# Graph layers on one core: next rows made in place, and far rows gathered in other places of the order

## The chip, the cores and the metric

The kernel runs on one core of a Trainium2 chip. The metric is the device time of one launch in microseconds, the median of several runs. The engines are TensorE (PE in the profile), VectorE (DVE), ScalarE (ACT), GpSimd (POOL) and SyncE (SP). SP and ACT issue plain DMAs, POOL issues the gathers (indirect DMAs, one row of a table for each of 128 partitions).

## The reference

Three graph layers over N = 50,000 nodes and E = 50,000 edges (the edges are sorted by dst), rows of D = 64 floats, hidden size 256, then a residual and a norm:

```python
xi = x[dst]
xj = x[src]
m = jnp.concatenate([xi, xj - xi], axis=-1)
h = jax.nn.relu(m @ w1 + bb1) @ w2 + bb2
agg = jax.ops.segment_sum(h, dst, num_segments=N)
cnt = jax.ops.segment_sum(jnp.ones((dst.shape[0],), h.dtype), dst, num_segments=N)
return agg / jnp.maximum(cnt, 1.0)[:, None]
...
x = _layernorm(x + _L0_gnn_ref(x, edge_index, ...), axis=-1)
```

Between layers a relu follows. Only nodes that are the dst of some edge have a row other than zero after a layer.

## The kernel before, in words

Edges are worked on in NG = 98 groups of 512 (T = 4 tiles of 128), rows in a padded count R = 50,176 = 128 x 392 (PER = 392 rows a partition). Every layer turns a group's rows (PE, L813), multiplies twice (L874, L841), sums runs of equal dst by a scan on DVE (L1377, L1394) and stores the rows of the group (ACT's queue, L1051).

**Preparation.** ACT loads all of x into the arena (L920), where each row has W = 65 words: 64 of x and, in the last, its place (the edge row that holds its sum, found by one-hot counting on DVE, ACT and PE up to about 150 us). When the places are read back (place_n, L935), ACT fills them in piece by piece and stores the seven pieces as node_table (L954 to L960). Meanwhile POOL gathers the far rows x[src] of the first EARLY = 36 groups straight from x (gather_sources, L640), without their places; SP stores each of them to xj_rows (finish_job, L487). The missing places of these 36 groups are looked up by matmul: a one-hot of the row (DVE makes it for the first LOOK_FIRST = 12 groups, L1281, ACT for the later ones, L978 and L981), PE's look (L781) and DVE's select (L1268).

**Next rows.** Layer 0 needs x[dst] of two edges for each pair of neighbouring edges. One gather fetches both: row dst of a table next_rows and the row behind it. next_rows[r] is x[r] if node r has an edge, else next_rows[r + 1], so that the row behind is the next dst that occurs. It is made backwards, in NEXT_CHUNKS = 28 chunks of two rows of each of SEGS = 7 segments of 56 rows. The row after each segment is fetched by seven gathers (L701). A chunk is loaded from x to the tile early (load_ahead, L937), DVE shows its mask in PSUM and copies twice under it (make_ahead, L1249), and ACT's queue stores it (store_ahead, L943). DVE and ACT do one chunk with each looked-up group (look_and_ring, hot_and_turn), and the last four chunks behind the last group.

**Order on POOL.** The order of its gathers is written out by hand (L698 to L710): the 36 groups from x; the seven after-rows; the wait for node_table (L704); the far groups 36 to BEFORE = 60 from node_table (gather_job, L630); the wait for the stored next rows (L708); then gather_round (L648), which gathers the pairs of eight groups a round and, between them, three far groups (late_places), four in the first FULLER = 2 rounds. SP stands on the other side of these (load_round, L512): it loads the pair indices and the far rows of a group when the slot four groups back is turned, stores each far group to xj_rows and loads the next job's index. At a round's start it waits until the far groups of slots 0 to 2 of the round before are stored. ACT copies a group's pair rows into place (L1010) and DVE chooses among them (choose, L1306).

Layers 1 and 2 gather the rows of the layer before, four gathers a group (L626), and the norm gathers pairs again (L685).

```python
wait_alone(pool, pair_idx_loaded[s], 16 * (use + 1))
for a in range(T // 2):
    pool.indirect_dma_start(
        out=paired_rows[s][:, 2 * a:2 * a + 2, :].rearrange("p a d -> p (a d)"), out_offset=None, in_=row_and_next,
        in_offset=bass.IndirectOffsetOnAxis(ap=pair_idx[s][:, 2 * a:2 * a + 1], axis=0))\
        .then_inc(paired[s], 16)
```

Of the kernel before, what the change touches and what calls it, by code (L numbers as in the profile page):

```python
# [44 lines left out]
P = 128  # L45
# [6 lines left out]
T = 4  # L52
# [14 lines left out]
RUN = 7  # L67
# [4 lines left out]
BEFORE = 60  # L72
FULLER = 2
HALF = PER // 2
LOOK_FIRST = 12
# [3 lines left out]
NEXT_CHUNKS = SEG // NEXT  # L79
STORE_LAG = 2 * SLOTS + 3  # L80
# [16 lines left out]
def program(nc, x, src, dst, dst_next, dst_prev, dst_line, dst_line_back, w1, b1, w2, b2, out):  # L97
    ctx = ExitStack()
    with ctx:
# [19 lines left out]
        next_rows = nc.dram_tensor("next_rows", [R, D], F32).ap()  # L119
        row_and_next = bass.AP(next_rows.tensor, 0, [[1, R * D], [1, 1]])  # L120
# [45 lines left out]
        node_rows = arena[:, :].rearrange("p (j w) -> p j w", w=W)  # L166
        same_run = carve(R // 4).bitcast(U8)
# [7 lines left out]
        early = sb("early", [P, SLOTS * SEGS * NEXT * D])  # L175
# [5 lines left out]
        ahead = early[:, :].rearrange("p (k s r d) -> p k s r d", k=SLOTS, s=SEGS, d=D)  # L181
# [51 lines left out]
        paired_rows = [sb(f"paired_rows{k}", [P, T, D]) for k in range(SLOTS)]  # L233
# [82 lines left out]
        node_stored = sem("node_stored")  # L316
# [9 lines left out]
        ahead_loaded = sems("ahead_loaded", SLOTS)  # L326
        ahead_step = sem("ahead_step")
        ahead_made = sem("ahead_made")
        ahead_stored = sems("ahead_stored", SLOTS)
# [124 lines left out]
        assert SLOTS == 4  # L454
# [22 lines left out]
        def _(sp):  # L477
# [124 lines left out]
        def _(pool):  # L602
# [95 lines left out]
            over_groups(pool, gather_sources, size=JOB_SLOTS, count=EARLY)  # L698
# [5 lines left out]
            pool.wait_ge(node_stored, 16 * PIECES)  # L704
# [3 lines left out]
            for j in range(SLOTS):  # L708
                pool.wait_ge(ahead_stored[j], 16 * sum(1 for c in range(NEXT_CHUNKS) if c % SLOTS == j))
# [171 lines left out]
        def _(act):  # L881
# [55 lines left out]
            def load_ahead(c, k):  # L937

                at = bass.ds(SEG - (c + 1) * NEXT, NEXT)
                act.dma_start(ahead[:, k, :, :, :], by_part(x).rearrange("p (s r) d -> p s r d", s=SEGS)[:, :, at, :])\  # L940
                    .then_inc(ahead_loaded[k], 16)

            def store_ahead(c, k):  # L943

                at = bass.ds(SEG - (c + 1) * NEXT, NEXT)
                act.dma_start(by_part(next_rows).rearrange("p (s r) d -> p s r d", s=SEGS)[:, :, at, :],
                              ahead[:, k, :, :, :]).then_inc(ahead_stored[k], 16)

            for k in range(SLOTS - 1):
                load_ahead(k, k)  # L950
            for a in range(PIECES):
                act.wait_ge(x_in_arena[a], 16)
            for a in range(PIECES):
                act.activation(piece_of(node_rows)[:, a, :, :, D].bitcast(I32),  # L954
                               place_n[:, :].rearrange("p (c a r) -> p a c r", a=PIECES, r=RUN)[:, a, :, :], ACT.Copy)\
                    .then_inc(node_filled, 1)
                act.wait_ge(node_filled, a + 1)
                act.dma_start(piece_of(by_part(node_table))[:, a, :, :, :].rearrange("p c r w -> p c (r w)"),  # L958
                              piece_of(node_rows)[:, a, :, :, :].rearrange("p c r w -> p c (r w)"))\
                    .then_inc(node_stored, 16)  # L960

            def turn_ahead(i, k):
                c, s, u = i * SLOTS + k, slot_of(k, 1), slot_uses(i, k, 1)
                wait_alone(act, ahead_made, c + 1)
                store_ahead(c, k)
                if not isinstance(c, int) or c + SLOTS - 1 < NEXT_CHUNKS:
                    if isinstance(i, int):
                        wait(act, ahead_stored[s], 16 * (u + 1))
                    else:
                        wait_alone(act, ahead_stored[s], 16 * (u + 1))  # L970
                    load_ahead(c + SLOTS - 1, s)

            def later_hot(i, k):
                g = i * SLOTS + k
                act.wait_ge(hi_spread, g + 1)
                wait_alone(act, row_found, (g - 1) * T)
# [7 lines left out]
            def hot_and_turn(i, k):  # L984
                later_hot(i + LOOK_FIRST // SLOTS, k)
                turn_ahead(i, k)

            over_groups(act, hot_and_turn, count=EARLY - LOOK_FIRST, peel=0)
            for c in range(EARLY - LOOK_FIRST, NEXT_CHUNKS):
                turn_ahead(c // SLOTS, c % SLOTS)  # L990
            act.wait_ge(node_stored, 16 * PIECES)
            act.wait_ge(line_stored, 32)
            act.wait_ge(paired[0], 16 * (T // 2))
            act.activation(near_half(0, 0), paired_rows[0][:, :, :], ACT.Copy).then_inc(copied, 1)

            for l in range(L):
                at = l * NG

                def stages(i, k):
# [7 lines left out]
                    if l == 0 and exists(n + 1):  # L1007
                        s_next, use = (k + 1) % SLOTS, i + (k + 1) // SLOTS
                        act.wait_ge(paired[s_next], 16 * (T // 2) * (use + 1))
                        act.activation(near_half(0, s_next), paired_rows[s_next][:, :, :], ACT.Copy).then_inc(copied, 1)  # L1010
# [74 lines left out]
        def _(dve):  # L1085
# [22 lines left out]
            dve.tensor_scalar(dst_word[:, :], dst_i[:, :], N - 1, D, ALU.min, ALU.mult).then_inc(same_prev_made, 1)  # L1108
# [140 lines left out]
            def make_ahead(n, i, k):  # L1249

                first = isinstance(n, int) and n == 0
                if first:
# [4 lines left out]
                dve.wait_ge(ahead_loaded[k], 16 * (i + 1))  # L1257
                dve.tensor_copy(skip_ps[(k + 1) % 2], skipped[:, :].rearrange("p (s r) -> p s r", s=SEGS)
                                [:, :, bass.ds(SEG - (n + 1) * NEXT, NEXT)]).then_inc(skip_shown, 1)
                wait_alone(dve, skip_shown, n + 1)  # L1260
                later = after_rows[:, :, :] if first else ahead[:, (k - 1) % SLOTS, :, 0, :]
                for r in range(NEXT - 1, -1, -1):
                    dve.copy_predicated(ahead[:, k, :, r, :], skip_ps[(k + 1) % 2][:, :, r:r + 1].broadcast_to([P, SEGS, D]), later)                            .then_inc(ahead_step if r else ahead_made, 1)
                    if r:
                        wait_alone(dve, ahead_step, (NEXT - 1) * n + NEXT - r)
                    later = ahead[:, k, :, r, :]
# [19 lines left out]
            def look_and_ring(i, k):  # L1286
                make_ahead((i - LOOK_FIRST // SLOTS) * SLOTS + k, i - LOOK_FIRST // SLOTS, k)
                select(i * SLOTS + k - 1)

            over_groups(dve, look, count=LOOK_FIRST)  # L1290
            for k in range(SLOTS):
                look_and_ring(LOOK_FIRST // SLOTS, k)
            with dve.Fori(LOOK_FIRST // SLOTS + 1, EARLY // SLOTS) as i:
                for k in range(SLOTS):
                    look_and_ring(i, k)
            select(EARLY - 1)
            for c in range(EARLY - LOOK_FIRST, NEXT_CHUNKS):
                make_ahead(c, c // SLOTS, c % SLOTS)
# [3 lines left out]
            dve.wait_ge(node_stored, 16 * PIECES)  # L1302
# [3 lines left out]
            def choose(n, k):  # L1306

                wait_alone(dve, copied, n + 1)
                if not isinstance(n, int) or n >= 2:
# [5 lines left out]
                                    paired_rows[k][:, 0:T:2, :]).then_inc(chosen, 1)  # L1315
# [181 lines left out]
```

## Time and profile before

| | us |
|---|---|
| median of 3 runs (2053.11 to 2055.48) | 2053.87 |
| the profiled execution's time | 2058.99 |
| its span, first to last instruction | 2056.9 |
| busy: PE / DVE / ACT / POOL | 1466.1 / 1399.4 / 1336.3 / 1499.5 |
| preparation ends, pair gathers begin | 333.6 |
| last pair gather of layer 0 | 764.2 |
| first gather of layer 1 | 787.6 |

Busy times say how long an engine's instructions ran; what an engine waited for is told by the releaser beside its idle time. "issue" is idle time in which the profile shows nothing that the engine waited for. Lines with a q behind the engine (ACTq, SPq) are DMAs that its queue issued.

### The profile page before, as it was taken

Reading aid. Unit: us, or ns where it says so; the run is one execution under the profiler, and the core shown is the slowest. Engines: PE = TensorE matmul, PEld = TensorE weight load, DVE = VectorE, ACT = ScalarE, POOL = GpSimd, SP = SyncE. Lnnn points to the kernel's source line nnn. Section 1 sums busy time; section 2 is a strip of 40 time slices with the busy share of each in tenths; the row PEclk is TensorE's granted clock in tenths of the full one; section 3 lists DMA queues with packets and bytes.
Section 4 is the critical chain, followed back from the end, with each engine's and each line's share of the span. In section 5 each row is a group of like instructions: output and inputs, shape, how many; then the busy total and the mean of one; then the engine's idle time right before and its main releaser. Section 6 shows DMA issues by size and latency. Waiting matters only on the chain.

```text
span 2056.9 us, 41299 instructions
## 1 busy us (share of the span) xinstructions
PE 1466.1 (71%) x7205; PEld 778.1 (38%) x7205; DVE 1399.4 (68%) x3812; ACT 1336.3 (65%) x2948; POOL 1499.5 (73%) x1594
## 2 busy tenths in 40 slices
PE   5874553899999996888888888688888888700000
PEld 2323442455555553444444444344444444300000
DVE  6999872566666655776777777466666666578877
ACT  6970652677777764555555555466667666588888
POOL 7776777777777765777777776677777777577776
PEclk9997876999999998999999999899999999955555
DMA  8859995565656553444444443455555555455555
GB/s 154 174 119 330 252 283 123 115 131 126 130 129 134 127 118 64 80 79 81 78 81 80 78 79 70 77 108 103 106 105 106 103 108 105 98 138 156 157 154 138
DMA packets 524951, 255.99 MB, mean 124 GB/s; under 512 B 371163, under 2 KB 492768, under 8 KB 524918
## 3 DMA queue, kind: packets, MB, share of 16 engines
q0 software_dynamic: 50400, 64.88, 20.5%
q10 hardware_dynamic: 213078, 111.72, 20.3%
q1 hardware_dynamic: 261440, 79.04, 16.9%
q14 instruction: 24, 0.20, 0.0%
q8 instruction: 9, 0.15, 0.0%
HBM read 150.88 MB, written 103.66 MB: 124 GB/s over the span
## 4 chain that ended last, share of the span: by engine, by line
POOL 36%; issue 25%; DMA 20%; PE 7%; DVE 7%; ACTq 2%; ACT 1%; DVEq 1%; SPq 1%; POOLq 0%
POOL rows L626 24%; DMA rows<-edge_rows,idx 9%; POOL job_rows L636 6%; POOL paired_rows L657 5%; DMA idx<-start_of 3%; DVE made_all L1122 3%; PE hidden_ps L874 2%; DMA job_rows<-node_table,job_idx 2%; POOL rows L685 2%; PE value_ps L841 2%; PE feat_ps L813 1%; DVE arena L1426 1%; ACTq L958 1%; DMA xj_rows<-job_rows 1%; DMA node_table<-arena 1%
## 5 line engine op out<-in xcount | busy, mean ns | idle before, releaser
L626 POOL DMA_INDIRECT rows<-edge_rows,idx x784 | 740.4, 944 | 276.1 <-issue 225.9
L874 PE MATMUL hidden_ps<-arena,w_sb 128*128 128x512 f32 x1176 | 588.9, 624 | 13.7 <-DVE arena L1341 6.0
L1035 ACT ACTIVATE arena<-hidden_ps,b_sb 128x512 f32<-128x512 f32 x588 | 393.4, 685 | 54.0 <-PE hidden_ps L874 42.3
L1018 ACT ACTIVATE arena<-value_ps,b_sb 64x256 f32<-64x256 f32 x588 | 276.1, 470 | 230.5 <-PE value_ps L841 217.0
L841 PE MATMUL value_ps<-arena,w_sb 128*64 128x256 f32 (+1 forms) x2352 | 321.8, 394 | 0.9 <-ACT arena L1035 0.8
L813 PE MATMUL feat_ps<-ident,rows 128*128 128x128 f32 x1176 | 188.4, 283 | 180.0 <-DMA rows<-edge_rows,idx 135.2
L1005 ACT ACTIVATE arena<-feat_ps 64x512 f32<-64x512 f32 (+1 forms) x294 | 174.2, 592 | 207.7 <-PE feat_ps L813 143.1
L874 PEld LDWEIGHTS hidden_ps<-arena,w_sb 128*128 128x128 f32 x1176 | 201.6, 191 | 273.8 <-issue 266.6
L1341 DVE TENSOR_TENSOR_SCAN arena<-arena,feat_ps 64x512 f32<-64x512 f32 (+1 forms) x196 | 250.1, 1276 | 74.1 <-PE feat_ps L813 69.3
L636 POOL DMA_INDIRECT job_rows<-node_table,job_idx x248 | 234.1, 944 | 86.8 <-issue 82.8
L813 PEld LDWEIGHTS feat_ps<-ident,rows 128*128 128x128 f32 x1176 | 133.3, 142 | 390.5 <-issue 227.9
L1377 DVE TENSOR_TENSOR_SCAN arena<-mask_ps,arena 65x512 f32<-65x512 f32 x196 | 250.0, 1275 | 37.4 <-ACT arena L1018 31.4
L685 POOL DMA_INDIRECT rows<-edge_rows,idx x196 | 189.9, 969 | 76.1 <-issue 61.8
L657 POOL DMA_INDIRECT paired_rows<-next_rows,pair_idx x196 | 185.0, 944 | 62.0 <-issue 57.0
L1394 DVE TENSOR_TENSOR_SCAN arena<-mask_ps,arena 128x512 f32<-128x512 f32 (+2 forms) x99 | 126.6, 1279 | 134.1 <-ACT arena L1018 133.9
L855 PE MATMUL back_ps<-ident,arena 65*128 65x65 f32 (+2 forms) x1180 | 186.3, 280 | 13.5 <-DVE arena L1377 9.0
L855 PEld LDWEIGHTS back_ps<-ident,arena 65*128 65x128 f32 (+2 forms) x1180 | 171.4, 208 | 55.7 <-issue 46.0
L644 POOL DMA_INDIRECT job_rows<-x_in,job_idx x144 | 139.8, 971 | 44.1 <-issue 42.0
L841 PEld LDWEIGHTS value_ps<-arena,w_sb 128*64 128x64 f32 x2352 | 143.3, 137 | 72.3 <-issue 5.2
L1075 ACT ACTIVATE sq<-arena,neg_mean 128x64 f32<-128x64 f32 x392 | 136.3, 348 | 14.5
L1426 DVE SCALAR_TENSOR_TENSOR arena<-rows,own_scale 128x64 f32<-128x64 f32 x392 | 95.0, 281 | 59.6 <-DMA rows<-edge_rows,idx 58.5
L916 ACT ACTIVATE made_all<-iota_lo,lo_offset 128x512 bf16<-128x512 int16 x196 | 122.1, 710 | 6.2 <-issue 5.3
(168 smaller groups left out, 1585.1 us busy)
## 6 DMA issues: line engine op xcount, KB each, us to landing
edge_rows<-made_all ACTq DMA_DIRECT2D x294, 128.0 KB
rows<-edge_rows SPq DMA_DIRECT2D x196, 128.0 KB
rows<-edge_rows,idx POOLq DMA_INDIRECT x980
xj_rows<-job_rows SPq DMA_DIRECT2D x98, 130.0 KB
node_table<-arena ACTq DMA_DIRECT2D x7, 1820.0 KB, 22.7
rows<-xj_rows SPq DMA_DIRECT2D x98, 130.0 KB
edge_rows<-made_all ACTq DMA_DIRECT2D x98, 130.0 KB
arena<-x_in ACTq DMA_DIRECT2D x7, 1792.0 KB, 12.2
```

Of the source, the lines that this page charges most:

```text
L626: pool.indirect_dma_start(out=places[:, t, :], out_offset=None, in_=table, in_offset=bass.IndirectOffsetOnAxis(ap=idx[k][:, t:t + 1], axis ...
L636: pool.indirect_dma_start(out=job_rows[j][:, t, :], out_offset=None, in_=node_table, in_offset=bass.IndirectOffsetOnAxis(ap=job_idx[j][:, ...
L657: pool.indirect_dma_start(out=paired_rows[s][:, 2 * a:2 * a + 2, :].rearrange("p a d -> p (a d)"), out_offset=None, in_=row_and_next, in_o ...
L685: pool.indirect_dma_start(out=flat[s][:, a * 2 * D:(a + 1) * 2 * D], out_offset=None, in_=table, in_offset=bass.IndirectOffsetOnAxis(ap=id ...
L813: last = pe.transpose(feat_ps[k % 2][:, t:G:T], rows[k][:, t, 1:1 + 2 * D], ident[:, :])
L841: last = pe.matmul(value_ps[e * D:(e + 1) * D, 0:c], w2_sb[:, l, h, :], hidden[b][:, h, e * G // 2:e * G // 2 + c], start=(h == 0), stop=( ...
L855: last = pe.transpose(back_ps[0:w // T, t, 0:wide], sums[k % 2][0:wide, 1 + t:w + 1:T], ident[0:wide, 0:wide])
L874: pe.matmul(hidden_ps[:, h, 0:span(l, n)], w1_sb[:, l, h * P:(h + 1) * P], feat[b][:, 0:span(l, n)], start=True, stop=True).then_inc(hidde ...
L1018: last = act.activation(value[b][0:D, e * G // 2:e * G // 2 + c], value_ps[e * D:(e + 1) * D, 0:c], ACT.Identity, bias=b2_sb[e * D:(e + 1) ...
L1035: act.activation(hidden[b][:, h, 0:span(l, n)], hidden_ps[:, h, 0:span(l, n)], ACT.Relu, bias=b1_sb[:, l * HH + h:l * HH + h + 1]).then_in ...
L1341: dve.tensor_tensor_scan(along(l, feat[k % 2][xi_part(l), 0:w]), same_run[xi_part(l), bass.ds(n * G, w)], along(l, feat_ps[k % 2][xi_part( ...
L1377: dve.tensor_tensor_scan(along(l, sums[b][0:D + 1, 1:w + 1]), mask_ps[b][0:D + 1, 0:w], along(l, value[b][0:D + 1, 0:w]), carry, ALU.mult, ...
```

## The change

The two rows of a chunk are copied in place, in the arena rows from which node_table was stored, and stored to next_rows with a row of 65 words, two chunks in one DMA (keep_ahead). The loads from x fall away. For this the pieces of node_table are now RUN = 8 rows of each segment, filled and stored from the last to the first, each with a semaphore of its own; a chunk waits for its piece. DVE makes the one-hots of the first LOOK_FIRST = 8 groups instead of 12, so that the 28 later groups match the 28 chunks; these loops are written out on ACT and DVE. POOL gathers the after-rows behind 32 instead of 36 groups from x. BEFORE is 52 instead of 60 and FULLER 10 instead of 2, and with that the rounds of eight groups are all written out on SP and POOL. A pair gather fetches 130 words instead of 128.

```diff
-RUN = 7
+RUN = 8
-BEFORE = 60
-FULLER = 2
+BEFORE = 52
+FULLER = 10
-LOOK_FIRST = 12
+LOOK_FIRST = 8
+SEEDS_FROM = 32
+KEPT = 2 * NEXT
...
-        next_rows = nc.dram_tensor("next_rows", [R, D], F32).ap()
-        row_and_next = bass.AP(next_rows.tensor, 0, [[1, R * D], [1, 1]])
+        next_rows = nc.dram_tensor("next_rows", [R, W], F32).ap()
+        row_and_next = bass.AP(next_rows.tensor, 0, [[1, R * W], [1, 1]])
...
+        seg_rows = arena[:, :].rearrange("p (s r w) -> p s r w", s=SEGS, w=W)
...
-        paired_rows = [sb(f"paired_rows{k}", [P, T, D]) for k in range(SLOTS)]
+        paired_rows = [sb(f"paired_rows{k}", [P, T, W]) for k in range(SLOTS)]
...
-            with eng.Fori(first, count // size - peel) as i:
-                for k in range(size):
-                    step(i, k)
+            if first < count // size - peel:
+                with eng.Fori(first, count // size - peel) as i:
+                    for k in range(size):
+                        step(i, k)
...
                     for j in range(LATE_SLOTS):
                         wait_alone(sp, job_stored[j], 16 * jobs)
+                    if isinstance(i, int) and i < FULLER:
+                        sp.wait_ge(job_stored[LATE_SLOTS], 16 * jobs)
...
-            over_groups(pool, gather_sources, size=JOB_SLOTS, count=EARLY)
+            over_groups(pool, gather_sources, size=JOB_SLOTS, count=SEEDS_FROM)
             pool.wait_ge(after_made, 1)
...
-            pool.wait_ge(node_stored, 16 * PIECES)
+            for m in range(SEEDS_FROM, EARLY):
+                gather_sources(m // JOB_SLOTS, m % JOB_SLOTS)
+            for a in range(PIECES):
+                pool.wait_ge(node_stored[a], 16)
...
-            for j in range(SLOTS):
-                pool.wait_ge(ahead_stored[j], 16 * sum(1 for c in range(NEXT_CHUNKS) if c % SLOTS == j))
+            pool.wait_ge(ahead_stored, 16 * (SEG // KEPT))
...
-            def load_ahead(c, k):
...
-            def store_ahead(c, k):
...
-            for k in range(SLOTS - 1):
-                load_ahead(k, k)
...
-            for a in range(PIECES):
+            for turn, a in enumerate(range(PIECES - 1, -1, -1)):
...
-                    .then_inc(node_stored, 16)
...
-            def turn_ahead(i, k):
...
+                    .then_inc(node_stored[a], 16)
+
+            def keep_ahead(c):
+
+                at = slice(SEG - (c + 1) * NEXT, SEG - (c + 1) * NEXT + KEPT)
+                act.wait_ge(ahead_made, c + 1)
+                act.dma_start(by_part(next_rows).rearrange("p (s r) w -> p s r w", s=SEGS)[:, :, at, :].rearrange("p s r w -> p s (r w)"),
+                              seg_rows[:, :, at, :].rearrange("p s r w -> p s (r w)")).then_inc(ahead_stored, 16)
...
+            for c in range(NEXT_CHUNKS):
+                later_hot(c + LOOK_FIRST)
+                if c % 2 == 0 and c:
+                    keep_ahead(c - 1)
+            keep_ahead(NEXT_CHUNKS - 1)
+            for a in range(PIECES):
+                act.wait_ge(node_stored[a], 16)
+            act.wait_ge(ahead_stored, 16 * (SEG // KEPT))
...
+            def make_ahead(n):
+
+                if n == 0:
                     dve.wait_ge(after_in, 16 * SEGS)
                     dve.wait_ge(facts_made, 3)
                 else:
                     dve.wait_ge(ahead_made, n)
...
+                at = SEG - (n + 1) * NEXT
+                dve.wait_ge(node_stored[at // RUN], 16)
+                shown = skip_ps[(n + 1) % 2]
...
                 for r in range(NEXT - 1, -1, -1):
...
+                    later = seg_rows[:, :, at + r + 1, 0:D] if at + r + 1 < SEG else after_rows[:, :, :]
+                    dve.copy_predicated(seg_rows[:, :, at + r, 0:D], shown[:, :, r:r + 1].broadcast_to([P, SEGS, D]), later)\
+                        .then_inc(ahead_step if r else ahead_made, 1)
...
             over_groups(dve, look, count=LOOK_FIRST)
...
+            for c in range(NEXT_CHUNKS):
+                make_ahead(c)
+                select(LOOK_FIRST + c - 1)
             select(EARLY - 1)
...
+            for a in range(PIECES):
+                dve.wait_ge(node_stored[a], 16)
+            dve.wait_ge(ahead_stored, 16 * (SEG // KEPT))
             for v in value:
                 dve.memset(v[COUNT:COUNT + 1, :], 1.0)
```

## Rows read from the trace of the kernel before

**Rows 1.** Busy time by stretch, layer 0: us, PE, PEld, DVE, ACT, POOL, PEclk, DMA share, GB/s.

```profile
600.00:700.00 100.00, 98.22 (x483) 52.40 (x483) 61.58 (x184) 73.63 (x139) 75.62 (x81) 1.00 0.62 132
```

**Rows 2.** Groups of instructions on POOL: busy us, mean ns, idle before and its releasers.

```profile
L636 POOL DMA_INDIRECT job_rows<-node_table,job_idx x248 | 234.1, 944 | 86.8 <-issue 82.8 <-DMA job_idx<-src_i 1.8 <-DMA pair_idx<-dst_word 1.5
...
L657 POOL DMA_INDIRECT paired_rows<-next_rows,pair_idx x196 | 185.0, 944 | 62.0 <-issue 57.0 <-DMA pair_idx<-dst_word 5.0
```

**Rows 3.** Timeline of POOL: start us, us, line, names, idle before.

```profile
196.30 0.95 POOL L701 DMA_INDIRECT after_rows<-x_in,after_row  x1 [0.30 <-issue]
208.79 0.94 POOL L636 DMA_INDIRECT job_rows<-node_table,job_idx  x1 [11.55 <-issue]
...
333.64 0.94 POOL L657 DMA_INDIRECT paired_rows<-next_rows,pair_idx  x1 [0.30 <-issue]
```

**Rows 4.** Waits of POOL, 328 to 765 us: us in total, times, longest us.

```profile
POOL paired_rows L657 <- issue: 57.0, 187, 0.3
...
POOL paired_rows L657 <- DMA pair_idx<-dst_word: 5.0, 9, 2.6
```

**Rows 5.** The chain that ended last, in layer 0: start us, us, what.

```profile
515.56 2.71 DMA pair_idx<-dst_word
...
729.45 4.24 DMA paired_rows<-next_rows,pair_idx
...
756.40 1.91 PE hidden_ps L874 x4
...
769.18 1.91 PE hidden_ps L874 x4
```

**Rows 6.** Timeline of ACT and its queue, around the first store of node_table.

```profile
155.87 2.01 ACTq L940 DMA_DIRECT2D early<-x_in  x3
...
158.50 1.52 ACTq L958 DMA_DIRECT2D node_table<-arena  x1
```

**Rows 7.** Busy time by stretch, while node_table is stored (columns as in rows 1).

```profile
170.00:180.00 10.00, 3.07 (x12) 1.54 (x13) 7.18 (x16) 0.60 (x2) 7.37 (x9) 0.50 1.06 340
```

**Rows 8.** Timeline of DVE: the ninth group's one-hot, chunks of next rows, the memsets.

```profile
198.83 1.40 DVE L1281 TENSOR_SCALAR made_all<-value_ps,two_parts 128x512 bf16<-128x512 f32 x2
...
209.53 0.21 DVE L1258 COPY feat_ps<-skipped 128x14 int32<-128x14 int32 x1
...
215.23 0.22 DVE L1258 COPY feat_ps<-skipped 128x14 int32<-128x14 int32 x1
...
225.57 0.18 DVE L1258 COPY feat_ps<-skipped 128x14 int32 x1 [1.07 <-DMA early<-x_in]
...
315.39 0.18 DVE L1258 COPY feat_ps<-skipped 128x14 int32<-128x14 int32 x1 [3.34 <-DMA early<-x_in]
...
317.11 1.02 DVE L1304 MEMSET arena<- 1x512 f32 x2 [0.16 <-issue]
```

**Rows 9.** Timeline of ACT: the one-hot of one later group.

```profile
223.65 1.27 ACT L978 ACTIVATE made_all<-value_ps,less_parts 128x512 bf16<-128x512 f32 x2 [1.56 <-PE mask_ps L781]
224.81 1.33 ACT L981 ACTIVATE made_all<-made_all,one 128x512 bf16<-128x512 bf16 x2
```

**Rows 10.** Line 946, the stores of next rows: ns min/median/max of the issue; time to landing.

```profile
L946 ACTq DMA_DIRECT2D next_rows<-early x28: 542/567/908, 211.2 to 317.0; - x28
...
DMA to landing us min/median/max: 3.7/4.8/6.7
```

**Rows 11.** Timelines of SP's queue and POOL, from round 1 to round 2.

```profile
405.33 0.49 SPq L492 DMA_DIRECT2D job_idx<-src_i  x1
...
409.37 0.50 SPq L497 DMA_DIRECT2D pair_idx<-dst_word  x1
...
413.52 0.94 POOL L657 DMA_INDIRECT paired_rows<-next_rows,pair_idx  x1 [0.30 <-issue]
```

**Rows 12.** Busy time by stretch, start of the later lookups (columns as in rows 1).

```profile
208.00:220.00 12.00, 6.90 (x68) 5.56 (x68) 11.72 (x48) 7.74 (x13) 8.50 (x9) 1.00 0.67 181
220.00:240.00 20.00, 9.70 (x73) 7.51 (x73) 14.89 (x55) 12.02 (x20) 15.10 (x17) 0.79 1.03 283
```

More of the change, by code:

```diff
@@ L173, in program @@
         pick_pair = carve((NG + 2) * D // 2, NG).bitcast(BF16).rearrange("k (a d) -> k a d", d=D)
-        early = sb("early", [P, SLOTS * SEGS * NEXT * D])
+        early = sb("early", [P, 5 * NG * T])
         hi_i = early[:, 0:NG * T].bitcast(I32)
@@ L315, in program @@
         node_filled = sem("node_filled")
-        node_stored = sem("node_stored")
+        node_stored = sems("node_stored", PIECES)
         has_made = sem("has_made")
@@ L452, in slot_uses @@
             return i if k >= lag else i - 1
-        assert SLOTS == 4
+        assert SLOTS == 4 and EARLY - LOOK_FIRST == NEXT_CHUNKS and RUN % NEXT == 0 and NEXT_CHUNKS % 2 == 0
         def place_of(l, n):
@@ L956, in _, with later_hot @@
                     .then_inc(node_filled, 1)
-                act.wait_ge(node_filled, a + 1)
+                act.wait_ge(node_filled, turn + 1)
                 act.dma_start(piece_of(by_part(node_table))[:, a, :, :, :].rearrange("p c r w -> p c (r w)"),
                               piece_of(node_rows)[:, a, :, :, :].rearrange("p c r w -> p c (r w)"))\
-                    .then_inc(node_stored, 16)
-            def turn_ahead(i, k):
[L963 to L974, printed above, removed]
+                    .then_inc(node_stored[a], 16)
[4 more added lines that the diff above has]
+                              seg_rows[:, :, at, :].rearrange("p s r w -> p s (r w)")).then_inc(ahead_stored, 16)
+            def later_hot(g):
+                k = g % SLOTS
                 act.wait_ge(hi_spread, g + 1)
-                wait_alone(act, row_found, (g - 1) * T)
+                act.wait_ge(row_found, (g - 1) * T)
                 for a in range(2):
@@ L982, in later_hot @@
                         .then_inc(later_hot_made, 1)
[L984 to L991, printed above, removed]
+            for c in range(NEXT_CHUNKS):
[6 more added lines that the diff above has]
+            act.wait_ge(ahead_stored, 16 * (SEG // KEPT))
             act.wait_ge(line_stored, 32)
             act.wait_ge(paired[0], 16 * (T // 2))
-            act.activation(near_half(0, 0), paired_rows[0][:, :, :], ACT.Copy).then_inc(copied, 1)
+            act.activation(near_half(0, 0), paired_rows[0][:, :, 0:D], ACT.Copy).then_inc(copied, 1)
             for l in range(L):
@@ L1009, in stages @@
                         act.wait_ge(paired[s_next], 16 * (T // 2) * (use + 1))
-                        act.activation(near_half(0, s_next), paired_rows[s_next][:, :, :], ACT.Copy).then_inc(copied, 1)
+                        act.activation(near_half(0, s_next), paired_rows[s_next][:, :, 0:D], ACT.Copy).then_inc(copied, 1)
                     g = n - 1
@@ L1247, in _ @@
             dve.wait_ge(lo_step, 6)
-            def make_ahead(n, i, k):
-                first = isinstance(n, int) and n == 0
-                if first:
+            def make_ahead(n):
+                if n == 0:
                     dve.wait_ge(after_in, 16 * SEGS)
@@ L1256, in make_ahead @@
                     dve.wait_ge(ahead_made, n)
[L1257 to L1261, printed above, removed]
+                at = SEG - (n + 1) * NEXT
+                dve.wait_ge(node_stored[at // RUN], 16)
+                shown = skip_ps[(n + 1) % 2]
+                dve.tensor_copy(shown, skipped[:, :].rearrange("p (s r) -> p s r", s=SEGS)[:, :, at:at + NEXT]).then_inc(skip_shown, 1)
+                dve.wait_ge(skip_shown, n + 1)
                 for r in range(NEXT - 1, -1, -1):
-                    dve.copy_predicated(ahead[:, k, :, r, :], skip_ps[(k + 1) % 2][:, :, r:r + 1].broadcast_to([P, SEGS, D]), later)                            .then_inc(ahead_step if r else ahead_made, 1)
+                    later = seg_rows[:, :, at + r + 1, 0:D] if at + r + 1 < SEG else after_rows[:, :, :]
+                    dve.copy_predicated(seg_rows[:, :, at + r, 0:D], shown[:, :, r:r + 1].broadcast_to([P, SEGS, D]), later)\
+                        .then_inc(ahead_step if r else ahead_made, 1)
                     if r:
-                        wait_alone(dve, ahead_step, (NEXT - 1) * n + NEXT - r)
-                    later = ahead[:, k, :, r, :]
+                        dve.wait_ge(ahead_step, (NEXT - 1) * n + NEXT - r)
             def select(g):
@@ L1284, in look @@
                     select(g - 1)
-            def look_and_ring(i, k):
-                make_ahead((i - LOOK_FIRST // SLOTS) * SLOTS + k, i - LOOK_FIRST // SLOTS, k)
-                select(i * SLOTS + k - 1)
             over_groups(dve, look, count=LOOK_FIRST)
[L1291 to L1295, printed above, removed]
+            for c in range(NEXT_CHUNKS):
+                make_ahead(c)
+                select(LOOK_FIRST + c - 1)
             select(EARLY - 1)
-            for c in range(EARLY - LOOK_FIRST, NEXT_CHUNKS):
-                make_ahead(c, c // SLOTS, c % SLOTS)
             dve.wait_ge(run_end_made, 2)
             dve.wait_ge(constants, 4)
-            dve.wait_ge(node_stored, 16 * PIECES)
+            for a in range(PIECES):
+                dve.wait_ge(node_stored[a], 16)
+            dve.wait_ge(ahead_stored, 16 * (SEG // KEPT))
             for v in value:
```

14 lines of the change are left out of this document (3 added, 11 removed).

## The prediction, made before the changed kernel was run

> **What bounds the kernel now.** I read the busy time by stretch first, then POOL's groups, its timeline and its waits, and last the chain that ended the first layer. PE looks like the bound of that layer: it is busy 98.22 us of a stretch of 100 us at full granted clock, where POOL shows 75.62 [rows 1]. But POOL's busy time leaves out the 0.30 us ahead of each gather. A gather takes 944 ns [rows 2], and from 208.79 to 333.64 us POOL starts 100 of them, so one costs 124.85 / 100 = 1.2485 us [rows 3]. From 328 us to the last pair gather of the layer no wait of POOL at "issue" is longer than 0.3 us, and those for a pair index add up to 5.0 us in nine, the longest 2.6 us [rows 4] (that one is at the very last group). So POOL runs without a hole from 208.79 us to the end of its work for the first layer. A round of eight groups with three far jobs is 28 gathers, 35.0 us; PE's eight groups take 34.1 us at a spacing of (769.18 - 756.40) / 3 = 4.26 [rows 5]. The two are nearly balanced, with POOL the later one: the chain leaves POOL only at the second pair gather of group 88 (729.45 us), which takes 4.24 us to land, and follows PE from there to the layer's end [rows 5].
>
> POOL's one real hole is the 11.55 us ahead of 208.79 us [rows 3], where it has finished the first 36 far groups and waits until the node table is stored.
>
> **The change, part by part.**
>
> *Gathers moved, none removed.* Before: 60 - 36 = 24 groups from the node table ahead of the pairs, then 2 rounds of four jobs and 10 of three: 24 + 8 + 30 = 62. After: 16 ahead, 10 rounds of four, 2 of three: 16 + 40 + 6 = 62. Up to the start of round 10 POOL issues the same count in either kernel. Pairs start 8 x 4 x 1.2485 = 40.0 us of gathers earlier, and rounds 2 to 9 take 32 gathers, 39.95 us, where they took 35.0: 8 x 5.0 = 40.0 us given back. Sum: 0. PE (34.1 us a round) then waits for POOL, which costs nothing more. With the eight jobs SP's index load and store of each move into those rounds (below). So only POOL's holes can change the layer's end. The seven gathers for the rows after each segment move ahead of four of the first 36 groups: again the same count.
>
> *Hole 1, the node table.* ACT no longer issues three loads (2.01 us at 155.87) ahead of the first store at 158.50 [rows 6], so fills and stores start 2.0 us earlier. The loads also held the DMA engines: 3 x 448 KB = 1.38 MB, at 340 GB/s in a stretch where the engines are full [rows 7] 4.0 us. The end of the stores, and with it POOL's restart, comes 2.0 us earlier if only the start counts and 4.0 if all the bytes do. Longer runs (2080 instead of 1820 bytes) and the new order of the pieces I cost at nothing, between +1 and -1 us. I take the middle, 3.0: restart at 208.79 - 3.0 = 205.8. The 64 gathers for 16 groups end at 205.8 + 64 x 1.2485 = 285.7 us. In the old kernel the same point of the count is 208.79 + 79.9 = 288.7.
>
> *Hole 2, the next rows.* Before, POOL came to this wait at 208.79 + 96 x 1.2485 = 328.7, when the last next rows, begun at 315.39 [rows 8], had landed. Now it comes 43 us earlier, so the making must be earlier too. DVE stops making one-hot rows after group 7: its first new chunk stands where group 8's are now, at 198.83. A chunk with the choice of a looked-up group behind it took (215.23 - 209.53) / 2 = 2.85 us while no load was late; later chunks waited for loads (at 225.57: 1.07 us) [rows 8]. Those loads are gone, and so are ACT's waits for the stores ahead of them. In place, the same two predicated copies run at a row pitch of 65 words; I cost that at 0, bounds -0.1 to +0.3 us a chunk. Chunk 28 is ready at 198.83 + 27 x 2.86 + 1.5 = 277.6. ACT's part is no longer than DVE's: four activations take 1.27 + 1.33 us [rows 9] and a DMA issue 0.57 [rows 10], one issue for two chunks, so 2.9 at worst without any overlap. The last store is twice the old size; the old ones landed in 3.7 to 6.7 us, median 4.8 [rows 10]. I take 5.5 (bounds 3.7 and 9): stored at 283.3 with 0.2 for the wait. That is 2.4 us ahead of POOL at 285.7, so hole 2 is empty, narrowly.
>
> *Waits for seven semaphores instead of one* (POOL, ACT, DVE): satisfied when reached, except piece 0's, which is hole 1. On DVE each chunk waits for its piece; the pieces are stored last rows first, as the chunks want them. ACT's new wait for the stored next rows has only the copy of the first pair behind it, which needs those rows anyway. Behind DVE's stand two memsets, 1.02 us together [rows 8], covered by the 4 job gathers and 2 pair gathers that POOL issues first (7.5 us); without that cover they would cost 1.0.
>
> *SP in rounds of four.* SP now also loads a job index and stores slot 3 in each round, and waits for that store ahead of the next round's pair indices; behind that wait stand the indices, and POOL waits for those. The old round 1 has the store but not the index load. There the index of the next round's first pair is issued at 409.37 and used by POOL at 413.52 [rows 11]; with 2.71 us to land [rows 5] some 1.4 us are to spare. A job index costs 0.49 us [rows 11], which leaves about 1.0 in each of nine rounds. I put 0.3 us for chance delays, bounds 0 and 9.
>
> *Wider pair rows* (520 bytes for 512) and unrolled rounds: the same number of gathers, and a gather takes the same 944 ns for 260 and for 512 bytes [rows 2]; 0. The Trainium skill ("Runtime: NRT & Kernel Launch", Instruction fetch mechanics) says that a taken branch to code outside the pages at hand stalls the engine, and that straight code is prefetched. By that each of the eight rounds that leave the loop would save a stall. But POOL's waits at "issue" never exceed the usual 0.3 us [rows 4], loop turns included, so by the row nothing is saved.
>
> Sum: -3.0 (hole 1) + 0 (hole 2) + 0.3 (SP) = -2.7 us. Layers 1 and 2 and the norm are untouched. The profiled execution has a span of 2056.9 and a time of 2058.99 us; the median of the runs is 2053.87, 5.1 below. I take the difference over: 2053.87 - 2.7 = 2051.2, rounded to 2051.
>
> **The rivals.**
>
> *Next rows come last (slower).* POOL stands at the wait for the stored next rows ahead of the pairs, and everything behind it (pairs, and the far jobs too) moves with it. The price is 27 us for each us of a chunk's pace over 2.86, less 2.4. It decides from 2.95 us a chunk, and passes +0.2% at 3.2. For it: chunks ran at (315.39 - 209.53) / 27 = 3.92 us before [rows 8], and PE's granted clock fell from 1.00 (2.4 GHz) to a mean of 0.79 (partly 1.2 GHz) in that loop, as its busy time fell from 6.90 of 12 us to 9.70 of 20 [rows 12]; a slower PE could set the pace. Against it: the first chunks ran at 2.85, and the waits seen later are for loads that are gone. At 3.3 us: 198.8 + 89.1 + 1.5 + 5.7 = 295.1, a loss of 6.4, 2060; at the old 3.92: 311.8, 2077. Chance 0.13.
>
> *SP too late in every round (slower).* At 1 us in each of nine rounds: -3.0 + 9 = +6, 2060. It decides from a lateness of 0.8 us; the margin of 1.0 us speaks against it. Chance 0.06.
>
> *Hole 1 closes by more (faster).* All 4.0 us of the bytes and 1 of the longer runs, with the next rows in time: restart at 203.8, -5.0, 2049. A quicker landing for group 88 than the 4.24 us of [rows 5] would add up to 1. Chance 0.27.
>
> *PE is the bound, and the earlier pairs count in full (faster).* Then the layer ends about 43 us earlier, 2011. PE's 98% speaks for it; POOL, which has no hole and would have to issue the same gathers in less time, excludes nearly all of it. Chance 0.02.
>
> **How the numbers follow.** The likeliest case has 0.52, with 2049.8 to 2054 of its own. 0.2% is 4.1 us, about what a measurement of this kernel can tell from no change. Faster: 0.27 + 0.02 = 0.29; same 0.52; slower 0.13 + 0.06 = 0.19. The range goes from 2047.5 (hole 1 at its best with the quicker landing) to 2060 (either slower rival at its middle price); left out are the PE rival, a few hundredths below, and the worse half of the slower ones, some 0.15 in all.
>
> **What the changed profile would show.** Right: POOL's hole ahead of the node jobs at 8 to 9.5 us; the first pair gather near 291 us; rounds of 40 us from there, with POOL's gaps at 0.30; PE busy about 85% in rounds 0 to 9; round 10 starting within 4 us of its old place; chunks every 2.9 us from 199. Wrong: a hole on POOL behind the 64 node-table gathers (next rows late), waits for pair indices in every round (SP), or a first layer that ends tens of us earlier (PE was the bound).

## The result and the profile after

The changed kernel took 2049.08 us (median of 7 runs, 2047.64 to 2051.79), the kernel before 2054.21 beside it (7 runs, 2053.11 to 2056.35): 0.9973 of before, interval 0.9963 to 0.9984. Two later comparisons gave 0.9976 (0.9967 to 0.9986) and 0.9971 (0.9960 to 0.9982). All three intervals lie below 1, so it is faster: by 4.6 to 5.2 us by the medians, 4.9 to 6.0 by the ratios. The ratios lie beyond 0.2%, the upper ends of their intervals do not. The profiled execution took 2051.79 us at a span of 2050.1 (before 2058.99 at 2056.9).

POOL's timeline after (start us, us, line, names, idle before); the rows answer to [rows 3]:

```profile
195.70 0.94 POOL L648 DMA_INDIRECT job_rows<-x_in,job_idx  x1 [0.31 <-issue]
198.89 0.94 POOL L640 DMA_INDIRECT job_rows<-node_table,job_idx  x1 [2.25 <-issue]
...
277.55 0.94 POOL L640 DMA_INDIRECT job_rows<-node_table,job_idx  x1 [0.30 <-issue]
283.31 0.94 POOL L640 DMA_INDIRECT job_rows<-node_table,job_idx  x1 [4.82 <-DMA next_rows<-arena]
...
288.30 0.94 POOL L661 DMA_INDIRECT paired_rows<-next_rows,pair_idx  x1 [0.30 <-issue]
```

POOL's waits from 280 to 780 us (us in total, times, longest), answering to [rows 4]:

```profile
POOL paired_rows L661 <- issue: 59.1, 194, 0.3
POOL job_rows L640 <- issue: 55.8, 183, 0.3
POOL job_rows L640 <- DMA next_rows<-arena: 4.8, 1, 4.8
POOL paired_rows L661 <- DMA pair_idx<-dst_word: 1.9, 2, 1.5
```

The profile shows no releaser ("issue") for the first of these holes. What it is for, the chain that ended last shows in the kernel before: the last store of the node table, and right behind its end POOL's queue.

```profile
184.93 22.75 DMA node_table<-arena
207.71 0.04 POOLq L705
...
208.79 0.94 POOL job_rows L636
```

The hole for the node table has shrunk from 11.55 us to 2.25 and ends 9.9 us earlier. A second hole has opened 64 gathers behind it: 4.82 us for the last store of the next rows. Before, POOL would have been at that point of its count at 288.7, so 283.31 is 5.4 us ahead, less than the first hole gave. From there nothing but gaps of 0.30 and 1.9 us of pair indices, and the first gather of the second layer starts 5.6 us earlier:

```profile
782.04 1.52 POOL L630 DMA_INDIRECT rows<-edge_rows,idx  x1 [23.27 <-DMA edge_rows<-made_all]
```

(787.62 before.) The other 1.2 us of the difference of the spans arise behind it, where both kernels do the same.

What ended the second hole stands in the chain that ended last (start us, us, what): the next rows' last chunk on DVE, its store, and then POOL at once:

```profile
276.82 0.70 DVE arena L1251
277.52 0.02 issue
277.55 0.66 DVE arena L1251
278.21 0.02 issue
278.23 4.82 DMA next_rows<-arena
283.05 0.26 issue
283.31 0.94 POOL job_rows L640
```

DVE's timeline shows the pace of the chunks; the copies of `skipped` open them, as at 209.53 in [rows 8]:

```profile
198.57 0.21 DVE L1247 COPY feat_ps<-skipped 128x14 int32<-128x14 int32 x1
...
201.47 0.22 DVE L1247 COPY feat_ps<-skipped 128x14 int32<-128x14 int32 x1
...
276.57 0.22 DVE L1247 COPY feat_ps<-skipped 128x14 int32<-128x14 int32 x1
```

That is 78.0 us for 27 chunks, 2.89 us each. And the first hole's side, ACT's timeline (answers to [rows 6]) and the busy time by stretch (to [rows 7], then to 220 to 240 us in [rows 12]):

```profile
155.93 0.30 ACT L946 ACTIVATE arena<-place_n 128x56 int32<-128x56 f32 x1 [12.27 <-DMA place_n<-place_rows]
156.26 0.62 ACTq L950 DMA_DIRECT2D node_table<-arena  x1
```

```profile
170.00:180.00 10.00, 3.31 (x14) 1.75 (x15) 7.22 (x15) 0.61 (x2) 7.56 (x9) 0.50 1.04 375
...
220.00:240.00 20.00, 12.22 (x119) 9.51 (x119) 19.54 (x77) 17.25 (x28) 15.10 (x16) 1.00 0.73 202
```

The first store is issued at 156.26 instead of 158.50, and the engines move 375 GB/s at a share of 1.04 where they moved 340 at 1.06. From 220 to 240 us DVE is busy 19.54 of 20 us and the granted clock stays at 1.00 (2.4 GHz), where it had fallen to 0.79. With no load to wait for, DVE sets the pace of the lookups, and TensorE is busy 12.22 us in this stretch instead of 9.70.

### The profile page after: what moved, and what is told of

Same layout as the page of the kernel before. It is cut to its first block, busy times and chain, and to the rows that moved or that the text cites. A ratio compares the mean times of both kernels' runs of the same rounds, so it can differ in the third digit from the quotient of the medians.

```text
span 2050.1 us, 40048 instructions
## 1 busy us (share of the span) xinstructions
PE 1471.1 (72%) x7205; PEld 772.5 (38%) x7205; DVE 1391.2 (68%) x3804; ACT 1345.3 (66%) x2964; POOL 1498.0 (73%) x1594
## 2 busy tenths in 40 slices
DMA packets 485755, 243.56 MB, mean 119 GB/s; under 512 B 370491, under 2 KB 447296, under 8 KB 485718
## 4 chain that ended last, share of the span: by engine, by line
POOL 44%; issue 26%; DMA 11%; DVE 11%; PE 5%; DVEq 1%; ACT 1%; ACTq 1%; POOLq 0%; SPq 0%
POOL rows L630 26%; POOL job_rows L640 8%; DMA rows<-edge_rows,idx 8%; POOL paired_rows L661 8%; DVE made_all L1110 3%; POOL rows L689 3%; DMA idx<-start_of 3%; PE hidden_ps L880 2%; DVE hidden_ps L1260 1%; DVE mask_ps L1260 1%; DVE arena L1251 1%; DVE arena L1408 1%; PE feat_ps L819 1%; PE value_ps L847 1%; DVE arena L1428 1%
## 5 line engine op out<-in xcount | busy, mean ns | idle before, releaser
L880 PE MATMUL hidden_ps<-arena,w_sb 128*128 128x512 f32 x1176 | 596.8, 631 | 12.9 <-DVE arena L1323 5.0
L847 PE MATMUL value_ps<-arena,w_sb 128*64 128x256 f32 (+1 forms) x2352 | 326.6, 399 | 0.9 <-ACT arena L1023 0.8
```

The lines of the kernel that those rows point to most:

```text
L847: last = pe.matmul(value_ps[e * D:(e + 1) * D, 0:c], w2_sb[:, l, h, :], hidden[b][:, h, e * G // 2:e * G // 2 + c], start=(h == 0), stop=( ...
L880: pe.matmul(hidden_ps[:, h, 0:span(l, n)], w1_sb[:, l, h * P:(h + 1) * P], feat[b][:, 0:span(l, n)], start=True, stop=True).then_inc(hidde ...
```

## The experiments

The theory on trial: layer 0 ends when POOL has issued its gathers, so only POOL's holes count, one for the node table and one for the next rows. The rivals: TensorE's late start bounds the layer; or the first hole closed for another reason than the one named. The time between ACT's first issue of that stage (the loads where they come first, else the first fill) and POOL's restart serves as the length of hole 1's cause, as it leaves out that stages ahead of it start up to 1.5 us apart from one execution to the next. In six executions with the changed stores and no loads it was 42.9 to 43.6 us. Before, it was 208.79 - 155.87 = 52.9.

**1. The old order, with next rows in place.**

```diff
-BEFORE = 52
-FULLER = 10
+BEFORE = 60
+FULLER = 2
```

> The changed kernel with the old order of the gathers (24 groups ahead of the pairs, four late groups only in the first two rounds of eight); next rows in place and runs of eight stay. Theory (layer 0 ends when POOL has issued its gathers, and only POOL's holes count): POOL restarts at 198.9 us as in the changed kernel, has 96 job gathers of 1.2485 us ahead of the wait for the next rows and comes to it at 318.7 us, 35 us after they are stored (283.3). The hole of 4.8 us is gone: 4.8 us less than the changed kernel, about 2044.3 us, 0.995 of before. Rival (pairs that come 40 us earlier give TensorE an earlier start, which is worth time): slower than the changed kernel, 2050 us or more.

Measured: 0.9965 of before (0.9951 to 0.9978). POOL restarts at 197.97 and has no second hole; the second layer's gathers start at 775.51 us, 6.5 earlier than in the changed kernel, of which 1.5 are an earlier start of the node table's stage (154.41 for 155.93). The 5.0 left are about the missing hole (4.82 less the usual 0.30): in layer 0 the theory holds. In the whole time the gain over the changed kernel, 1 to 2 us by the ratios of different chips, is less than half of the one expected and not resolved. In the profiles the difference arises behind layer 0: from there to the end the changed kernel takes 1268.1 us, this one 1270.8, though both do the same there; in the fourteen profiles of this case that part takes 1267 to 1271.

**2. Twenty groups ahead of the pairs.** The same edit with 56 and 6.

> The changed kernel with 20 groups ahead of the pairs and four late groups in the first six rounds. Theory (POOL's holes alone): 80 instead of 64 seeded or table jobs' gathers ahead of the wait, POOL comes to it at 198.9 + 80 x 1.2485 = 298.8 us, 15 us after the next rows are stored; no hole there, the same time as with the old order: about 2044.3 us, 0.995 of before, equal to the run with the old order within 1 us. Rival (earlier pairs are worth time): between the changed kernel and the run with the old order, or faster than the latter by 2 us or more.

Measured: 0.9954 (0.9940 to 0.9967). The pairs start at 303.51 us, 19.5 earlier than in experiment 1, and the second layer's gathers at 776.46, no earlier: in layer 0, earlier pairs are worth nothing. The median is 1.8 us below that of experiment 1, more than the 1 us that the theory allowed and less than the rival's 2. In the profiles this lies behind layer 0 (1267.1 us from the second layer's first gather to the end, 1270.8 there) and is not explained.

**3. The new order alone**, in the kernel before.

```diff
-BEFORE = 60
-FULLER = 2
+BEFORE = 52
+FULLER = 10
...
+                    if isinstance(i, int) and i < FULLER:
+                        sp.wait_ge(job_stored[LATE_SLOTS], 16 * jobs)
```

> The kernel before with the new order of the gathers alone (16 groups ahead of the pairs, four late groups in ten rounds). Theory (POOL's holes alone): POOL restarts at 208.8 us, has issued the 64 gathers ahead of the pairs at 288.7 us and then waits for next rows that the old ring makes by about 320 us: a hole of some 32 us, about 2086 us, 1.016 of before. Rival (TensorE's late start bounds layer 0): as fast as before or faster, since the first pairs still come at 325 us and not 334 us.

Measured: 1.0134 (1.0118 to 1.0149), 2084.61 us against 2057.06. POOL's timeline:

```profile
206.79 0.94 POOL L639 DMA_INDIRECT job_rows<-node_table,job_idx  x1 [10.43 <-issue]
...
317.12 0.94 POOL L639 DMA_INDIRECT job_rows<-node_table,job_idx  x1 [30.74 <-DMA next_rows<-early]
...
322.12 0.94 POOL L660 DMA_INDIRECT paired_rows<-next_rows,pair_idx  x1 [0.30 <-issue]
```

The hole is the one expected, and it costs nearly its whole length (27.5 us of 30.7), though the pairs start 11.5 us earlier than in [rows 3]. TensorE does not bound the layer. The rows also show that these stores, which are those of the kernel before, can end sooner than they did there: 206.79 - 155.57 = 51.2 us.

**4. Runs of eight rows alone**, in the kernel before.

```diff
-RUN = 7
+RUN = 8
```

> The kernel before with runs of eight rows (2080 bytes) in the node table's stores instead of seven (1820 bytes), nothing else. Theory (the longer run is what shortens the stores): they take 39.6 us instead of 45.3 us, POOL restarts at 203.1 us instead of 208.8 us, no other hole opens: 5.7 us less, about 2048.3 us, 0.997 of before. Rival (the stores are shorter in the changed kernel because the loads beside them are gone): rate and restart as before, 340 to 345 GB/s, 208.8 us, 1.000 of before.

Measured: 0.9995 (0.9986 to 1.0004). POOL restarts at 204.73 us, 49.0 us behind the first issue: 2.2 us less than in experiment 3, 3.9 less than in the profile of before. From 170 to 180 us the engines moved 385 GB/s; but in experiment 3, with runs of seven, 375. So of the theory's 5.7 us, 1.7 are the difference of two executions of the same stores, and 1.8 did not come at all. That leaves 2.2 us of POOL's wait to the run length, from one execution each and little more than that difference; in the whole time 0.8 us, not told from nothing.

**5. The first three loads behind the stores**, in the kernel before.

```diff
-            for k in range(SLOTS - 1):
-                load_ahead(k, k)
             for a in range(PIECES):
                 act.wait_ge(x_in_arena[a], 16)
...
                     .then_inc(node_stored, 16)
+            for k in range(SLOTS - 1):
+                load_ahead(k, k)
```

> The kernel before with its first three loads of the next rows' ring (448 KB each) issued behind the seven stores of the node table instead of ahead of them; nothing else. POOL's restart behind the node table came at 208.8 us in the profile of before and at 206.8 us in the run with the new order alone, which has the same stores. Theory (the 1344 KB of loads ahead of the stores held the same 16 DMA engines: 3.9 us at 340 GB/s, 3.7 us at 365 GB/s): restart at 203 to 205 us, the ring's first chunk, made at 209.5 us, still finds its rows, and the whole time is 3.5 to 4 us shorter, 0.998 of before. Rival (the stores end when the queue's bytes and the gathers beside them are through, in whatever order): restart within 1 us of 206.8 to 208.8 us and 1.000 of before.

Measured: 0.9979 (0.9970 to 0.9988), 2049.13 us against 2053.24: 4.1 us less. POOL's restart:

```profile
197.40 0.95 POOL L701 DMA_INDIRECT after_rows<-x_in,after_row  x1 [0.30 <-issue]
201.65 0.95 POOL L636 DMA_INDIRECT job_rows<-node_table,job_idx  x1 [3.30 <-issue]
```

46.8 us behind the first fill: 4.4 to 6.1 us less than with the loads ahead. That is no less than the 4.0 us of the loads' bytes: they count in full. The restart is earlier than the 203 to 205 us expected.

**6. Experiments 4 and 5 together**, without next rows in place and without the new order.

> The kernel before with the three loads behind the stores and with runs of eight rows in the stores: both parts of the change that touch the node table's stores, without next rows in place and without the new order. Theory (these two are the whole of what the change gained): restart at 198 to 201 us as in the kernels with next rows in place (198.0 to 198.9 us), no other hole in POOL's gathers, and the time of the changed kernel with the old order: 0.9965 of before within 0.0015. Rival (next rows in place gain something of their own, fewer waits on DVE and 24 MB less through the engines): slower than the changed kernel with the old order by 0.0015 or more.

Measured: 0.9972 (0.9961 to 0.9982), 2047.33 us. Restart at 199.97 us, 45.2 us behind the first fill, no other hole in POOL's gathers. Within 0.0007 of experiment 1: whether making the rows in place gains anything of its own is not decided. (The bytes that it saves are 12.4 MB by the two profiles, 255.99 and 243.56 MB, where the expectation put 24.) Two edits of the stores and loads reach what the whole change reached.

**7. The changed kernel once more**, beside experiments 5 and 6 on the same chip.

> The changed kernel once more, unaltered, on the chip of these runs, to tell executions apart from kernels. Theory (POOL's two holes): restart at 198 to 199 us, a hole of 4 to 5 us for the next rows near 283 us, 0.9973 of before within 0.0010. Rival (the hole of 4.8 us was of that one execution): a hole below 2 us, and a time as the runs with 20 or 24 groups ahead, 0.9955 to 0.9965.

Measured: 0.9976 (0.9967 to 0.9986), 2048.69 us. Restart at 198.46 us, a hole of 4.98 us that ends at 283.02. Both holes are of the kernel, not of one execution.

**8. Runs of 56 rows**, in the kernel before (`RUN = 56`); a single run.

> The kernel before with runs of 56 rows (14560 bytes, eight times as long) in the node table's stores. Theory (the engines are busy over 100 % of the time in every stretch of the stores, so a longer run can only save what lies between runs): as with runs of eight rows, 380 GB/s and a restart at 203.5 to 205 us. Rival (each run costs a fixed time): at 1820 bytes a run took 80.3 to 84.9 ns, at 2080 bytes 90 to 93 ns; with 5 ns of fixed time in it eight times longer runs would save 5 %, 2 us more: restart at or below 203 us.

Both the theory and the rival were wrong. The busy time by stretch, and POOL's waits from 150 to 215 us:

```profile
170.00:180.00 10.00, 4.02 (x18) 2.41 (x19) 7.29 (x15) 0.00 (x0) 3.16 (x4) 0.50 1.01 415
180.00:190.00 10.00, 8.11 (x71) 6.70 (x70) 9.65 (x39) 0.00 (x0) 3.85 (x5) 0.86 1.01 418
```

```profile
POOL job_rows L644 <- DMA xj_rows<-job_rows: 16.4, 3, 6.2
```

The stores run at 415 GB/s, but POOL issues 4 and 5 gathers in these stretches instead of 9 and 8. It waits for the buffers of the groups gathered first, whose small stores are held up; the chain that ended last has one that took 22.78 us from SP's issue to its end:

```profile
175.57 22.78 DMA xj_rows<-job_rows
```

The table's gathers start at 212.96 us, later than before. The run took 2058.46 us, beside 2053.24 of before.

**9. Runs of 14 rows** (`RUN = 14`); a single run.

> The kernel before with runs of 14 rows (3640 bytes) in the node table's stores. Runs of seven rows (1820 bytes) moved 340 to 375 GB/s in the stretch 170 to 180 us, runs of eight (2080 bytes) 374 to 385 and runs of 56 (14560 bytes) 415. Theory (length): between eight and 56 rows, 385 to 405 GB/s, restart at 204 us or earlier. Rival (3640 like 1820 is no multiple of 32 bytes, 2080 and 14560 are): as with seven rows, at or below 375 GB/s and a restart at 206 to 209 us. A third (long runs hold up the small loads and stores that the seeds wait for): waits of POOL for job rows between 158 and 200 us, as the 16 us of them with 56 rows, here some 2 to 5 us.

Measured: 397 GB/s from 170 to 180 us, so in this one execution a run that is no multiple of 32 bytes was not slower for that. POOL waited 0.9 us for a store of gathered rows and restarted at 205.62 us, 50.0 us behind the first issue, no earlier than with eight rows in spite of the rate. One run, 2054.68 us beside 2053.47 of before.

**10. Four more groups gathered ahead of the node table**, next rows in place, old order.

```diff
-EARLY = 36
-BEFORE = 52
-FULLER = 10
-LOOK_FIRST = 8
+EARLY = 40
+BEFORE = 60
+FULLER = 2
+LOOK_FIRST = 12
```

> The changed kernel with the old order of 24 groups ahead of the pairs, and 40 instead of 36 of them gathered from the input ahead of the node table, so that four groups fewer need the table (and four more are looked up, which DVE does ahead of the next rows). Theory (POOL's holes alone): 16 more gathers of 1.2485 us cover the rest of the wait for the node table: no hole above 0.4 us there, the next rows are stored 11 us later, at about 294 us, POOL comes to them at about 316 us, no hole: 2 us less than with 20 groups ahead, about 0.9950 of before. Rival (the lookups of four more groups, on TensorE and DVE, or the stores of seeds beside the node table, cost as much as the hole): as with 20 groups ahead or slower.

Measured: 2044.57 us, 0.9941 (0.9927 to 0.9954); experiment 11, on the same chip, 2.1 us more. POOL's timeline has no hole left at either place:

```profile
215.60 0.95 POOL L648 DMA_INDIRECT job_rows<-x_in,job_idx  x1 [0.30 <-issue]
216.86 0.94 POOL L640 DMA_INDIRECT job_rows<-node_table,job_idx  x1 [0.30 <-issue]
...
316.71 0.95 POOL L640 DMA_INDIRECT job_rows<-node_table,job_idx  x1 [0.30 <-issue]
...
321.70 0.94 POOL L661 DMA_INDIRECT paired_rows<-next_rows,pair_idx  x1 [0.30 <-issue]
```

This is the best version: 11.9 us less than before and 6.6 less than the changed kernel beside it (experiment 12).

**11 and 12. Twenty groups ahead again, and the changed kernel beside it.**

> The kernel with 20 groups ahead of the pairs once more, unaltered, beside the changed kernel on the same chip. Theory (the hole of 4.8 to 5.0 us for the next rows is the whole difference): no such hole, 4 to 5 us less than the changed kernel of the same call. Rival (the earlier gain was the chip's): within 1.5 us of the changed kernel.

> The changed kernel, unaltered, beside the two runs above on the same chip. Theory: 4 to 5 us more than with 20 groups ahead, 0.9975 of before within 0.0010, the hole near 283 us again. Rival: within 1.5 us of the run with 20 groups ahead.

Measured: 2046.70 us (0.9951, 0.9937 to 0.9965) and 2051.21 us (0.9971, 0.9960 to 0.9982), 4.5 us apart. POOL's timelines at the wait for the next rows, of twenty groups and then of the changed kernel:

```profile
301.92 0.94 POOL L640 DMA_INDIRECT job_rows<-node_table,job_idx  x1 [0.30 <-issue]
303.16 0.94 POOL L661 DMA_INDIRECT paired_rows<-next_rows,pair_idx  x1 [0.30 <-issue]
```

```profile
276.77 0.95 POOL L640 DMA_INDIRECT job_rows<-node_table,job_idx  x1 [0.31 <-issue]
283.04 0.94 POOL L640 DMA_INDIRECT job_rows<-node_table,job_idx  x1 [5.33 <-DMA next_rows<-arena]
```

The second hole, 5.33 less the usual 0.30, is the whole difference: the second layer's gathers start at 777.91 and 782.57 us, 4.7 apart. The order that the change chose costs 4.5 us, and sixteen groups is just too few: the next rows are stored at 283, so POOL needs 283 - 198.5 = 84.5 us of other gathers, 68 of them; sixteen groups are 64, twenty are 80.

## Why the prediction was right and wrong

**POOL as the bound: right.** Of the orders tried, each cost what its hole on POOL did (30.7 us of hole, 27.5 us of time in experiment 3; 5.0 and 4.5 in 11 and 12), and pairs that start 11 to 20 us earlier brought the end of layer 0 no nearer (experiments 2 and 3). The rival in which TensorE is the bound is out.

**Moved gathers at zero: right.** With POOL's first pair gather at 288.30, rounds 0 to 9 took 39.95 us each in the trace after, at gaps of 0.30. Round 10 starts at 687.77 instead of 693.22 us: 5.45 us, not within the 4 foretold, since the two holes moved it so. TensorE was busy 91% from 300 to 600 us where about 85% was foretold.

**The next rows' own time: right.** Chunks at 2.89 us (2.86 foretold), the last ready at 278.2 (277.6), landed and seen by POOL at 283.31 (283.3). That the end agrees to 0.1 us is luck: the rows were ready 0.6 us late and landed 0.6 us sooner than foretold.

**SP in rounds of four: no cost.** 0.3 us more was put in; pair indices cost POOL 1.9 us in all, before 5.0.

**Hole 1: the step that failed.** It was put at 3.0 us, at most 5.0 with all the bytes and 1 us for the runs; it was 9.9 by the restart, 9.8 by the stage's length (52.9 to 43.1, the mean of six). By the runs this is made up so. The execution of before that the sum started from was itself slow in its stores: the same stores took 51.2 us in experiment 3, so 1.7 us is the difference of two executions. (That execution took 2058.99 us in all, more than any of the seven runs above.) The loads ahead gave 4.4 us from there (experiment 5): all their bytes, no less than the upper bound of 4.0 us, and not the middle. Runs of eight gave 1.7 (5 to 6) to 2.2 us (3 to 4), where nothing within 1 us was put. The last 2 us, from experiment 6's 45.2 to 43.1, came with the rest of the change: in experiment 6 the three loads are issued behind the stores (from 181.90 us) and share the engines with their end; in the changed kernel there are none. That it is the loads and not the new order of the pieces was not tried by itself. Only the loads' part stands clear of the 1.7 us and is borne out by the whole time (4.1 us); the parts of the runs and of the rest come from single executions of the kernels compared and are no firmer than 2 us.

**Hole 2: put at nothing, it was 4.5 us.** The prediction's own sign of being wrong, a hole on POOL behind the 64 gathers, is the one that came. The rows came when foretold; POOL came 7 us too early for them. The two holes were added as if independent, and of the first, what went beyond 2.4 us more than foretold had to return in the second. The prediction had that margin ("2.4 us ahead of POOL") and its rival with the late rows, but let that rival decide by the pace of the chunks alone, from 2.95 us; with POOL there at 278.5 it decided from 2.7 on. So 9.9 - 4.5 = 5.4 us were left on POOL instead of 2.7, and the time fell beyond the 0.2% of the likeliest case. The rival in which hole 1 closes by more named the time (2049), by a restart at 203.8 and rows in time; the true way was a restart at 198.9 and rows too late. So that the forecast of 2051 lies only 2 us from the time, and this rival on it, is luck: the 6.9 us by which hole 1 closed further than forecast and the 4.5 us of hole 2, put at nothing, cancel for the most part.

**The rule against the loop's stalls.** The prediction set a rule of the Trainium skill ("Runtime: NRT & Kernel Launch", Instruction fetch mechanics) aside, by the row that shows no stall. After the change ten rounds are straight code, and none of POOL's 377 waits at "issue" from 280 to 780 us is longer than 0.3 us, as in the loop: the row stands, nothing was saved.

## What to carry to other kernels

An issuer that waits for two things in turn is not costed by adding two terms: work out when it arrives at the second from what the first gives, at both ends of the first's range, and keep enough work between them for the better end; here four groups more between the waits were worth 4.5 us. Loads that stood ahead of urgent stores on full DMA engines cost all their bytes here, and moving them behind gave about as much as the larger change did (0.9979 beside 0.9976). And a term that is a difference against one profiled execution carries that execution's own scatter, here 1.7 us of 50, so a second profile of the same stage belongs to it.

## What was unexpected of the hardware

While all 16 engines were full (170 to 180 us), the rate at which they moved bytes, most of them strided stores to memory, rose with the length of the run: 340, 368 and 375 GB/s in three executions with 1820 bytes, 374 to 385 in nine with 2080, 397 in one with 3640, 415 in one with 14560. The first step is no larger than the scatter of the executions with 1820 bytes; the longest runs stand clear of it. With the longest runs, small stores of SP's queue took so long that POOL waited 6.2, 5.2 and 5.0 us for them, and the faster stores made the kernel no faster. The Trainium skill ("DMA: Bandwidth & Descriptors", Queues, rings and completion order) says that an engine serves its queues in turn, a whole packet at a time; longer packets ahead of small ones would give such waits, and the trace with 56 rows agrees, though it does not show the packets' order.
